# A new step order, 185 unread matmuls for 99, and the other order of ScalarE's waits, in a four-layer gated attention and expert stack on one core

## The chip, the core and the metric

One Trainium2 chip, one core. The metric is the device time of one execution in microseconds (us); the kernel before took 467.79 us (median of 3 runs, 467.69 to 468.42). The engines are PE (TensorE matmul; PEld its weight load), DVE (VectorE), ACT (ScalarE), POOL (GpSimd) and SP, which issues the DMAs.

## The reference, cut to what matters

```python
# x, ctx: (8, 128, 128) float32; eight tiles of 128 tokens x 128 features
x = x + tanh(g_xattn[0]) * _L0_xattn_ref(_layernorm(x), ctx, ctx, ...)   # decay-gated attention, 8 heads
x = x + tanh(g_ffn[0])   * _L0_ffn_ref(_layernorm(x), Wg, W_in, W_out)   # 8 experts, top 2, capacity 320, GELU
x = x + tanh(g_xattn[1]) * _L1_xattn_ref(_layernorm(x), ctx, W, b)       # linear, plus a mean over ctx
x = x + tanh(g_ffn[1])   * _L1_ffn_ref(_layernorm(x), ...)               # 16-bit quantised gated FFN
x = x + tanh(g_xattn[2]) * _L2_xattn_ref(_layernorm(x), ctx, ...)        # masked, then cross attention, 16 heads
x = x + tanh(g_ffn[2])   * _L2_ffn_ref(_layernorm(x), ...)               # 8 experts, top 2, SiLU
x = x + tanh(g_xattn[3]) * _L3_xattn_ref(_layernorm(x), ctx, ctx, ...)   # cross attention, 16 heads
x = x + tanh(g_ffn[3])   * _L3_ffn_ref(_layernorm(x), ...)               # 8 small experts and a shared one
return x
```

In the quantised FFN each `act_qdq` needs the maximum over the whole tensor before the next product can begin.

## The kernel before

All of it is one program with x kept in SBUF. The work is cut into 662 steps, each a stage and a tile: `("x0_score", 5)` is the scores of layer 0's attention for tile 5. Stages of layer 0's attention begin with x0, of its experts with f0, of layer 1 with x1 and f1, of layer 2 with x2, a (masked attention), b (cross attention) and f2, of layer 3 with x3, c and f3. Attention stages run over eight tiles; expert stages over 16 pairs of expert and half of the tokens.

The order is written out by hand as numbers: the table `PLACE` (line 86) gives each step its place, and `schedule()` (line 135) sorts by it. Each engine's block walks the same list and emits what its part of a step is, so an engine does its work in the order of the list, and waits on semaphores for the others. PSUM has eight banks; `Banks` hands them out in the order of the list, in turn, and keeps for each bank one semaphore that counts the fillings and one that counts the emptyings. A buffer that is used by turns (`% 2`) makes its writer wait until the reader of two tiles ago has done: that is the wait for room.

Table `WARM` (line 171) names steps ahead of which PE runs matmuls whose result nobody reads; they keep PE busy. They write into the bank that the step itself is about to fill, and stand ahead of all waits of the step but the one for that bank:

```python
for _ in range(WARM.get((stage, b), 0)):
    u = banks.take(pe, stage, b, psum_units(stage, b)[0])
    one(u, identb[:, :], maskT[:, :, :].rearrange("p h q -> p (h q)"))
```

In the profile they are `L730 MATMUL psum<-maskT,identb 128x512 bf16`; 99 of them are in the program, and in the changed kernel the helper's line is L736.

On ACT most steps empty a bank into SBUF, with `copy_free` (line 1118) or an exponential or an activation. Each needs the wait for the bank to be filled (`banks.get`), and those with a buffer by turns also the wait for room:

```python
elif stage == "x0_value":
    if b >= 2:
        banks.filled(act_, "x0_back", b - 2, "u")
    copy_free(stage, b, "u", avT0[:, b % 2, :, :], ...)
```

An ACT instruction carries one wait; when a step writes two, the other becomes an instruction of the sequencer ahead of it (EVENT_SEMAPHORE). Which of the two stands alone is seen in the section on the change.

Stages that are named below: `x0_value` and `x0_back` (lines 847 to 863 on PE: product with the values, and transposes back), then POOL's power in `x0_back` (line 716); `f0_t` (transpose of z, ACT's copy and 16-bit copy, POOL's `zTl`, line 672); `f0_up` (12 matmuls of 512 columns), `f0_cut` (ACT L1182, POOL L667), `f0_down` (24 matmuls of 128 columns); `f0_count`, which ends a chain of small DVE instructions of the router; `x1_t`, `x1_out`, `f1_z`, `f1_t`, two steps of layer 1 for each tile; `f1_scale`, `f1_gate`, `f1_prod`, `f1_out`, the four maxima over everything; `w8`, the transposes of the quantised weights; `f1_down`, the last product of the quantised FFN.

Of the kernel before, what the change touches and what calls it, by code (L numbers as in the profile page):

```python
# [15 lines left out]
P = 128  # L16
# [111 lines left out]
    "c_wt": [586, 599, 604, 618, 628, 631, 639, 646], "c_wo": [592, 603, 608, 623, 630, 635, 644, 648],  # L128
    "f3_z": [594, 612, 622, 626, 640, 641, 649, 652], "f3_t": [606, 615, 625, 632, 645, 650, 653, 654],
    "f3_route": [636, 655], "f3_up": [638, 657], "f3_gt": [643, 658], "f3_gate": [647, 659], "f3_down": [651, 660],  # L130
    "f3_back": [656, 661],
}


# [130 lines left out]
def gated_stack(nc, t):  # L265
    order = schedule()
    with ExitStack() as ctx:
# [69 lines left out]
        w1 = late[:, 0:2 * D]  # L337
# [1468 lines left out]
```

## Time and profile before

| | before |
|---|---|
| median of 3 runs | 467.79 us |
| the profiled execution, its own time | 468.9 us |
| its span | 467.1 us |
| mean granted TensorE clock | 0.944 of 2.4 GHz |
| busy in the span | PE 388.7 us, DVE 374.5, ACT 312.1, POOL 233.7 |

The span is what the trace covers, 1.8 us less than the execution's own time. Busy time on PE is that of pipelined matmuls: each row's time reaches past the start of the next one, so the distance of two starts says what a matmul costs. The column of the granted clock has no record before 32.8 us and shows 1.00 there. A row of the chain of waits gives the piece of the path, not the instruction's whole time.

### The profile page before, as it was taken

Reading aid. Unit: us, or ns where it says so; the run is one execution under the profiler, and the core shown is the slowest. Engines: PE = TensorE matmul, PEld = TensorE weight load, DVE = VectorE, ACT = ScalarE, POOL = GpSimd, SP = SyncE. Lnnn points to the kernel's source line nnn. Section 1 sums busy time; section 2 is a strip of 40 time slices with the busy share of each in tenths; the row PEclk is TensorE's granted clock in tenths of the full one; section 3 lists DMA queues with packets and bytes.
Section 4 is the critical chain, followed back from the end, with each engine's and each line's share of the span. In section 5 each row is a group of like instructions: output and inputs, shape, how many; then the busy total and the mean of one; then the engine's idle time right before and its main releaser. Section 6 shows DMA issues by size and latency. Waiting matters only on the chain.

```text
span 467.1 us, 11432 instructions
## 1 busy us (share of the span) xinstructions
PE 388.7 (83%) x4179; PEld 257.0 (55%) x4210; DVE 374.5 (80%) x1061; ACT 312.1 (67%) x662; POOL 233.7 (50%) x325
## 2 busy tenths in 40 slices
PE   3777767699999887028999989888999999899985
PEld 2655444457566543008566667665656667667442
DVE  7448979976989877989867888989888879887842
ACT  2459769565555267533998979877558568999660
POOL 7316898836667589704455521234775756211100
PEclk9999986799999899557999999999999999999999
DMA  7960000560000000000000000000000000000001
GB/s 230 225 46 19 1 2 0 195 151 2 2 1 1 1 1 1 0 0 2 1 1 3 2 2 3 3 1 3 1 1 1 2 1 4 2 3 3 1 1 46
DMA packets 26003, 11.30 MB, mean 24 GB/s; under 512 B 16358, under 2 KB 22876, under 8 KB 25948
## 3 DMA queue, kind: packets, MB, share of 16 engines
q1 hardware_dynamic: 25948, 10.56, 9.3%
q8 instruction: 35, 0.57, 0.5%
q14 instruction: 20, 0.16, 0.1%
HBM read 10.03 MB, written 0.52 MB: 23 GB/s over the span
## 4 chain that ended last, share of the span: by engine, by line
PE 47%; DVE 30%; ACT 10%; issue 7%; POOL 5%; DMA 1%; DVEq 0%; SPq 0%; ACTq 0%
PE psum L730 14%; PE psum L916 6%; DVE qs L1724 4%; POOL work L667 3%; ACT phase L1290 3%; PE psum L901 3%; PE psum L902 3%; PE psum L903 3%; DVE work L1612 2%; PE psum L1006 2%; ACT phase L1121 2%; DVE at L1624 2%; DVE stats L1331 2%; PE psum L952 2%; PE psum L1096 2%
## 5 line engine op out<-in xcount | busy, mean ns | idle before, releaser
L586 POOL TENSOR_TENSOR rstd<-mv,mhalf 128x1 f32<-128x1 f32 x88 | 48.5, 555 | 102.0 <-DVE mv L1333 101.6
L667 POOL TENSOR_TENSOR work<-work 128x512 f16<-128x512 f32 x64 | 74.4, 1186 | 42.4 <-ACT work L1182 42.4
L1724 DVE TENSOR_REDUCE qs<-psum 128x4 f16<-128x512 f32 x96 | 59.6, 688 | 7.8 <-PE psum L1006 7.4
L1121 ACT ACTIVATE phase<-psum 128x1024 f16<-128x1024 f16 (+2 forms) x60 | 50.7, 867 | 8.5 <-PE psum L730 5.3
L1235 ACT ACTIVATE work<-psum 128x512 f32<-128x512 f32 x64 | 37.4, 595 | 25.8 <-PE psum L903 23.0
L1182 ACT ACTIVATE work<-work 128x512 f16<-128x512 f32 x64 | 37.7, 627 | 22.8 <-DVE work L1612 16.1
L1290 ACT ACTIVATE phase<-psum 128x512 f32<-128x512 f32 x96 | 49.8, 617 | 1.5 <-PE psum L730 1.4
L916 PE MATMUL psum<-wout,work 128*128 128x128 f16 x768 | 49.0, 222 | 1.9 <-POOL work L667 1.7
L916 PEld LDWEIGHTS psum<-wout,work 128*128 128x128 f16 x768 | 45.6, 99 | 7.8 <-POOL work L667 3.6
L901 PE MATMUL psum<-zTh,split 128*128 128x512 f16 x128 | 49.8, 389 | 0.1
L902 PE MATMUL psum<-zTl,split 128*128 128x512 f16 x128 | 49.6, 387 | 0.0
L903 PE MATMUL psum<-zTh,split 128*128 128x512 f16 x128 | 49.5, 387 | 0.0
L1612 DVE TENSOR_TENSOR work<-work,psum 128x512 f32<-128x512 f32 x64 | 41.9, 680 | 8.3 <-ACT work L1235 7.2
L1624 DVE SCALAR_TENSOR_TENSOR at<-psum,gate,at 128x128 f32<-128x128 f32 x112 | 31.2, 340 | 6.4 <-PE psum L916 6.1
L1121 ACT ACTIVATE zT<-psum 128x128 f32<-128x128 f32 x64 | 17.6, 288 | 23.0 <-PE psum L743 22.8
L648 POOL TENSOR_SCALAR_AFFINE_SELECT phase<-phase 128x512 f32<-128x512 f32 x32 | 19.2, 630 | 17.0 <-ACT phase L1290 17.0
L730 PE MATMUL psum<-phase,late 128*32 128x128 f32 x768 | 26.3, 276 | 0.2
L730 PE MATMUL psum<-maskT,identb 128*128 128x512 bf16 x74 | 24.5, 414 | 2.0 <-DVE t L1534 1.4
L1339 DVE TENSOR_SCALAR z<-x,mv,rstd 128x128 f32<-128x128 f32 x64 | 22.6, 364 | 1.7 <-POOL rstd L586 1.6
L743 PE MATMUL psum<-ident,z 128*128 128x128 f32 x64 | 19.0, 321 | 5.3 <-DVE z L1339 4.5
L730 PEld LDWEIGHTS psum<-phase,late 128*32 128x32 f32 x768 | 19.3, 109 | 4.1 <-issue 1.3
L903 PEld LDWEIGHTS psum<-zTh,split 128*128 128x128 f16 x128 | 12.8, 100 | 15.9 <-issue 1.4
(334 smaller groups left out, 939.5 us busy)
## 6 DMA issues: line engine op xcount, KB each, us to landing
stage_f<-in_L_ffn_W_in SPq DMA_DIRECT2D x1, 2048.0 KB, 8.5
stage_f<-in_L_ffn_w SPq DMA_DIRECT2D x1, 2048.0 KB, 8.7
x<-in_x SPq DMA_DIRECT2D x1, 512.0 KB, 4.2
c<-in_ctx SPq DMA_DIRECT2D x1, 512.0 KB, 5.4
w<-in_L_ffn_W SPq DMA_DIRECT2D x2, 256.0 KB
out<-x SPq DMA_DIRECT2D x8, 64.0 KB, 1.6
phase<-in_L_ffn_w_up SPq DMA_DIRECT2D x1, 192.0 KB
phase<-in_L_ffn_w_gate SPq DMA_DIRECT2D x1, 192.0 KB
```

Of the source, the lines that this page charges most:

```text
L586: ch.do(pool.tensor_tensor(rstd[:, col:col + 1], mv[:, col, 1:2], mhalf[:, 0:1], ALU.pow), sem("rstd_ready"))
L667: ch.do(pool.tensor_tensor(hidl[:, n % 2, k, :], act[:, n % 2, k, :], hidh[:, n % 2, k, :], ALU.subtract), sem("hid_low"))
L730: return mm_(out, a, b_, start=True, stop=True)
L901: mm_(u, winh[stage[:2]][:, e, f:f + P], xh, start=True, stop=False)
L902: mm_(u, winh[stage[:2]][:, e, f:f + P], xl, start=False, stop=False)
L903: last = mm_(u, winl[stage[:2]][:, e, f:f + P], xh, start=False, stop=True)
L916: last = mm_(u[:, j * D:(j + 1) * D], h_[:, n % 2, k, j * P:(j + 1) * P], wout16[:, w_, e, k, :], start=(k == 0 and i == 0), stop=(k == 1 ...
L1121: ch.do(A(out, view(u), ACT.Copy), banks.freed(stage, b, name))
L1290: ch.do(A(pT[:, n % 2, j, :, :], u, ACT.Exp, scale=scale), banks.freed(stage, b, f"t{j}"))
L1612: ch.do(tt(act[:, n % 2, k, :], act[:, n % 2, k, :], u, ALU.mult), free_of(stage, b, f"g{k}"))
L1624: ch.do(stt(acc[:, bb, :], ps, s, acc[:, bb, :], ALU.mult, ALU.add), fr)
L1724: ch.do(v.tensor_reduce(groups(qs[:, b, :, 3 * DA:3 * DA + 1], 4)[:, j], u, AX.X, ALU.max, negate=True), free_of(stage, b, f"s{j}"))
```

## The change

1. `PLACE` has other numbers for most steps. Each engine still does the same instructions, at other places of its queue.
2. `WARM` has 185 unread matmuls in place of 99, by stretch: layer 0's attention 37 for 21; from `f0_t` to the first `f0_down` 31 for 8; from `x1_t` to `f1_scale` and `w8` 46 for 29; from `f1_gate` to `f1_down` 24 for 10; in stages x2, a and b 24 for 17; in f2 2 for 3; in x3 and c 8 for 5; in f3 13 for 6.
3. On ACT the wait for the filled bank is written ahead of the wait for room, in every step that has both.

```diff
-    "x0_stack": [37, 38, 44, 50, 59, 64, 72, 79], "x0_score": [40, 41, 46, 56, 63, 70, 78, 88],
+    "x0_stack": [37, 38, 44, 49, 57, 63, 68, 75], "x0_score": [39, 42, 48, 54, 61, 67, 74, 80],
...
 WARM = {
-    ("x0_stack", 0): 1, ("x0_stack", 5): 5, ("x0_stack", 6): 2, ("x0_score", 0): 1, ("x0_score", 1): 1,
-    ("x0_score", 2): 1, ("x0_score", 3): 2, ("x0_score", 4): 1, ("x0_score", 5): 2, ("x0_score", 6): 1,
-    ("x0_score", 7): 1, ("x0_back", 0): 1, ("x0_back", 4): 1, ("x0_back", 5): 1, ("f0_t", 0): 2, ("f0_t", 1): 2,
-    ("f0_t", 3): 2, ("f0_t", 7): 1, ("f0_count", 0): 1, ("w8", 2): 6, ("x1_t", 3): 1, ("x1_t", 4): 4,
-    ("x1_t", 5): 2, ("x1_t", 6): 1, ("x1_t", 7): 2, ("x1_out", 1): 3, ("x1_out", 2): 2, ("f1_t", 0): 2,
-    ("f1_t", 5): 1, ("f1_t", 6): 1, ("f1_t", 7): 4, ("f1_gate", 0): 5, ("f1_prod", 0): 1, ("f1_out", 0): 4,
...
+    ("x0_stack", 0): 3, ("x0_back", 0): 2, ("x0_score", 2): 1, ("x0_stack", 4): 1, ("x0_value", 3): 3,
+    ("x0_score", 4): 3, ("x0_value", 4): 4, ("x0_back", 3): 1, ("x0_score", 5): 2, ("x0_value", 5): 4,
+    ("x0_stack", 7): 1, ("x0_value", 6): 2, ("x0_back", 5): 1, ("x0_back", 6): 1, ("x0_value", 7): 7,
+    ("x0_back", 7): 1, ("f0_t", 2): 1, ("f0_t", 3): 3, ("f0_t", 4): 6, ("f0_t", 5): 3, ("f0_up", (0, 0)): 3,
+    ("f0_t", 6): 1, ("f0_t", 7): 1, ("f0_route", 0): 1, ("f0_up", (1, 0)): 5, ("f0_count", 0): 6,
+    ("f0_down", (0, 0)): 1, ("x1_t", 1): 2, ("x1_out", 1): 1, ("x1_out", 2): 2, ("w8", 0): 1, ("x1_t", 3): 3,
+    ("x1_out", 3): 1, ("x1_t", 4): 1, ("x1_out", 4): 2, ("f1_t", 0): 7, ("f1_t", 1): 1, ("x1_t", 6): 3,
+    ("x1_t", 7): 5, ("x1_out", 7): 1, ("f1_t", 2): 2, ("f1_t", 3): 3, ("f1_t", 4): 4, ("f1_t", 5): 1, ("f1_t", 6): 2,
+    ("f1_scale", 0): 3, ("w8", 2): 1, ("f1_gate", 0): 8, ("f1_prod", 0): 4, ("f1_out", 0): 3, ("f1_down", 0): 8,
...
-            def copy_free(stage, b, name, out, view):
+            def copy_free(stage, b, name, out, view, room=None):
                 u = banks.get(act_, stage, b, name)
+                if room is not None:
+                    act_.wait_ge(*room)
                 ch.do(A(out, view(u), ACT.Copy), banks.freed(stage, b, name))
...
                 elif stage == "x0_value":
-                    if b >= 2:
-                        banks.filled(act_, "x0_back", b - 2, "u")
-                    copy_free(stage, b, "u", avT0[:, b % 2, :, :], lambda u: u[:, 0:2 * P].rearrange("p (g q) -> p g q", g=2))
+                    copy_free(stage, b, "u", avT0[:, b % 2, :, :], lambda u: u[:, 0:2 * P].rearrange("p (g q) -> p g q", g=2),
+                              banks.filled_at("x0_back", b - 2, "u") if b >= 2 else None)
...
                 elif stage in ("f0_up", "f2_up"):
                     for k in range(2):
+                        u = banks.get(act_, stage, b, f"a{k}")
                         if n >= 2:
                             act_.wait_ge(sem("hid_low"), 2 * (n - 2) + k + 1)
-                        u = banks.get(act_, stage, b, f"a{k}")
```

The same is done in `f0_cut`, `x0_stack`, `x0_score`, `x0_back`, the `again`, `exp` and `av` stages of the three attentions, and `f3_down`. The three places that the prediction speaks of most:

PE between the last two tiles of layer 0's attention and the first expert product. Before, from the scores of tile 7 (`maskT,identb` at L832 is a real one, the mask) to the first `f0_up` (L901):

```order
L832 MATMUL psum<-maskT,identb 128x512 x2
L836 MATMUL psum<-phase 128x128 x8
L730 MATMUL psum<-phase 128x128 x8
L730 MATMUL psum<-split,work 32x128 x8
L861 MATMUL psum<-ident,phase 128x128 x2
L730 MATMUL psum<-maskT,identb 128x512 x2
L743 MATMUL psum<-ident,z 128x128 x3
L767 MATMUL psum<-ident,late 128x128 x2
L730 MATMUL psum<-wB,b1c 2x128
L901 MATMUL psum<-zTh,split 128x512
```

Of the change, the same piece from the router's transpose (L787) on; the lines are six higher:

```order
L787 MATMUL psum<-ident,router 128x8
L736 MATMUL psum<-maskT,identb 128x512 x7
L736 MATMUL psum<-split,work 32x128 x8
L736 MATMUL psum<-maskT,identb 128x512
L867 MATMUL psum<-ident,phase 128x128 x2
L749 MATMUL psum<-ident,z 128x128 x2
L736 MATMUL psum<-maskT,identb 128x512
L749 MATMUL psum<-ident,z 128x128
L736 MATMUL psum<-maskT,identb 128x512 x3
L749 MATMUL psum<-ident,z 128x128
L736 MATMUL psum<-maskT,identb 128x512 x6
L749 MATMUL psum<-ident,z 128x128
```

Seven unread matmuls now stand ahead of tile 7's `x0_value`, and the transposes of z for tiles 0 to 2 (L749), which were earlier in the queue, stand behind its `x0_back`, with unread ones between them.

PE at the router's count in layer 0's experts. Before:

```order
L903 MATMUL psum<-zTh,split 128x512
L730 MATMUL psum<-maskT,identb 128x512
L730 MATMUL psum<-oh,ones 128x128
L730 MATMUL psum<-oh,tri 128x128
L916 MATMUL psum<-wout,work 128x128 x24
```

Of the change:

```order
L909 MATMUL psum<-zTh,split 128x512
L736 MATMUL psum<-maskT,identb 128x512 x6
L736 MATMUL psum<-oh,ones 128x128
L736 MATMUL psum<-oh,tri 128x128
L736 MATMUL psum<-maskT,identb 128x512
L922 MATMUL psum<-wout,work 128x128 x24
```

Six stand ahead of the count in place of one, and one more ahead of the first `f0_down`.

ACT at the scores of layer 0's attention, with the waits; the last name in the brackets is the one that the ACTIVATE itself carries, a name ahead of it belongs to the sequencer's instruction. Before, tile 2 (exponential of bank 0) and tile 3's stack:

```order
L1202 ACTIVATE split<-psum 128x512 [waits bank0_full,bank4_full]
L1202 ACTIVATE split<-psum 128x512 [waits bank1_full]
L1155 ACTIVATE phase<-c 128x8x16
L1156 ACTIVATE phase<-c 128x8x16
L1121 ACTIVATE phase<-psum 128x256 [waits bank4_full]
L1121 ACTIVATE phase<-psum 128x1024 [waits bank5_full,bank3_full]
```

Of the change, the same stages:

```order
L1209 ACTIVATE split<-psum 128x512 [waits bank3_full,bank0_full]
L1209 ACTIVATE split<-psum 128x512 [waits bank1_full]
L1129 ACTIVATE phase<-psum 128x1024 [waits bank2_full,bank4_full]
L1129 ACTIVATE phase<-psum 128x1024 [waits bank5_full]
L1129 ACTIVATE phase<-psum 128x256 [waits bank6_full]
```

Before, the bank that is to be emptied (0, 5) is waited for by the sequencer's instruction and the room by the ACTIVATE; now it is the other way round (the ACTIVATE waits for 0 and 4, the banks that it empties). What is written last stands alone.

## Rows read from the trace of the kernel before

**Rows 1.** The page, first part: busy us, share of the span, instructions.

```profile
PE 388.7 (83%) x4179; PEld 257.0 (55%) x4210; DVE 374.5 (80%) x1061; ACT 312.1 (67%) x662; POOL 233.7 (50%) x325
```

**Rows 2.** Busy time by stretch: us, each engine's busy us, granted clock, DMA, GB/s.

```profile
67.00:77.00 10.00, 7.51 (x34) 3.26 (x35) 7.29 (x25) 6.71 (x20) 8.28 (x11) 0.50 0.00 1
...
87.40:94.20 6.80, 6.16 (x34) 4.40 (x35) 6.49 (x15) 1.82 (x3) 3.90 (x4) 0.50 1.00 346
94.20:151.60 57.40, 56.44 (x514) 36.17 (x513) 47.99 (x121) 32.20 (x58) 35.16 (x33) 1.00 0.12 28
...
159.10:162.50 3.40, 3.40 (x16) 2.40 (x14) 2.99 (x13) 1.00 (x4) 2.02 (x4) 0.50 0.00 0
...
186.40:217.10 30.70, 8.78 (x33) 6.96 (x34) 27.40 (x50) 12.25 (x15) 11.36 (x8) 0.50 0.00 0
217.10:320.00 102.90, 95.47 (x1503) 67.68 (x1515) 85.00 (x248) 87.73 (x208) 41.62 (x74) 1.00 0.01 2
```

**Rows 3.** Chain of waits, single unread matmuls in it: start us, us, what.

```profile
30.75 0.43 PE psum L730
...
62.09 0.22 PE psum L730
```

**Rows 4.** Timeline of PE from tile 6 of `x0_value` to the first `f0_up`.

```profile
62.45 0.64 PE L730 MATMUL psum<-split,work 128*32 128x128 f32 x16
...
67.40 1.08 PE L730 MATMUL psum<-split,work 128*32 128x128 f32 x16 [2.00 <-DVE t L1534]
69.04 0.69 PE L861 MATMUL psum<-ident,phase 128*128 128x128 f32 x2 [0.55 <-ACT phase L1121]
69.52 1.06 PE L730 MATMUL psum<-maskT,identb 128*128 128x512 bf16 x2
...
74.12 0.61 PE L901 MATMUL psum<-zTh,split 128*128 128x512 f16 x1
```

**Rows 5.** Chain of waits, ACT behind PE: one wait, then two (first, last).

```profile
16.22 0.31 PE psum L743
16.55 0.29 ACT zT L1121
...
41.73 0.68 PE psum L730 x16
42.49 0.31 ACT phase L1121
...
458.03 3.65 PE psum L1096 x8
...
461.76 0.79 ACT t L1313
```

**Rows 6.** Timeline of POOL between tile 7 of `x0_back` and the first `f0_down`.

```profile
71.17 1.64 POOL L716 TENSOR_TENSOR hr<-hv,mhalf 128x8 f32<-128x8 f32 x1 [0.94 <-DVE hv L1528]
...
73.30 0.45 POOL L672 TENSOR_TENSOR zTl<-zT,zTh 128x128 f16<-128x128 f32 x1
74.54 0.56 POOL L586 TENSOR_TENSOR rstd<-mv,mhalf 128x1 f32<-128x1 f32 x1 [0.79 <-DVE mv L1333]
...
86.75 2.28 POOL L667 TENSOR_TENSOR work<-work 128x512 f16<-128x512 f32 x2
```

**Rows 7.** Timeline of PE at `f0_count` and the first two `f0_down`.

```profile
88.05 0.81 PE L730 MATMUL psum<-oh,ones 128*128 128x128 f32 x2 [3.61 <-DVE oh L1363]
...
89.14 2.74 PE L916 MATMUL psum<-wout,work 128*128 128x128 f16 x24
...
95.55 1.50 PE L916 MATMUL psum<-wout,work 128*128 128x128 f16 x24
```

**Rows 8.** Timeline of PE in layer 1, up to `f1_scale` and `f1_up`.

```profile
158.09 0.33 PE L743 MATMUL psum<-ident,z 128*128 128x128 f32 x1 [1.68 <-DVE z L1339]
...
164.40 0.39 PE L929 MATMUL psum<-w1T,cmeanB 128*128 128x128 f32 x2
...
168.67 0.49 PE L730 MATMUL psum<-ident,mx 128*128 128x128 f32 x2 [0.19 <-DVE mx L1637]
169.21 1.24 PE L730 MATMUL psum<-maskT,identb 128*128 128x512 bf16 x5
...
171.55 0.67 PE L730 MATMUL psum<-c,w8T 128*128 128x512 f32 x1 [0.78 <-ACT w8T L1121]
```

**Rows 9.** Timeline of DVE, the first half of the quantised input ready.

```profile
170.56 0.47 DVE L1649 TENSOR_SCALAR c<-c 128x512 f32<-128x512 f32 x1
```

**Rows 10.** Timeline of PE at `f1_out` and `f1_down`.

```profile
208.29 0.80 PE L730 MATMUL psum<-ident,mx 128*128 128x128 f32 x2 [7.80 <-DVE mx L1692]
211.62 5.49 PE L952 MATMUL psum<-w8T,split 128*128 128x128 f32 x24 [2.54 <-DVE split L1702]
```

More of the change, by code:

```diff
@@ L128 @@
[L128 to L131, printed above, removed]
[19 rows of a table added]
+    "a_kv": [259, 262, 264, 271, 277, 278, 286, 312], "a_stack": [269, 272, 273, 279, 283, 293, 301, 321],
+    "a_max": [275, 281, 284, 294, 297, 306, 317, 326], "a_again": [280, 287, 291, 299, 308, 320, 330, 342],
@@ new lines @@
+    "a_exp": [282, 290, 296, 303, 314, 325, 337, 350], "a_av": [288, 295, 304, 315, 324, 340, 352, 361],
+    "b_kv": [289, 300, 310, 327, 328, 347, 354, 367], "a_back": [292, 302, 311, 329, 334, 349, 358, 368],
+    "a_wt": [298, 309, 318, 335, 345, 362, 372, 379], "a_wo": [305, 316, 333, 338, 351, 369, 377, 384],
+    "a_norm": [313, 322, 339, 346, 359, 375, 381, 389], "b_qt": [319, 331, 343, 355, 366, 382, 387, 416],
+    "b_q": [323, 336, 348, 360, 380, 385, 392, 424], "b_stack": [332, 344, 356, 365, 390, 396, 398, 431],
@@ L132 @@
+    "f3_route": [636, 655], "f3_up": [639, 656], "f3_gt": [643, 657], "f3_gate": [647, 659], "f3_down": [651, 660],
+    "f3_back": [658, 661],
 }
@@ L1176, in _ @@
                     n = up_turn[stage[:2] + "_up", b]
-                    if n >= 2:
-                        banks.filled(act_, *list(down_turn)[n - 2], "u")
                     for k in range(2):
                         banks.emptied(act_, stage[:2] + "_up", b, f"g{k}")
+                        if n >= 2 and k == 0:
+                            banks.filled(act_, *list(down_turn)[n - 2], "u")
                         ch.do(A(hidh[:, n % 2, k, :], act[:, n % 2, k, :], ACT.Copy), sem("hid_high"))
@@ L1190, in _ @@
                 elif stage == "x0_stack":
-                    if b >= 2:
-                        banks.filled(act_, "x0_score", b - 2, "s1")
-                    copy_free(stage, b, "qk", qk0[:, b % 2, :, :], lambda u: as16(u).rearrange("p (s q) -> p s q", s=8))
+                    copy_free(stage, b, "qk", qk0[:, b % 2, :, :], lambda u: as16(u).rearrange("p (s q) -> p s q", s=8),
+                              banks.filled_at("x0_score", b - 2, "s1") if b >= 2 else None)
                     copy_free(stage, b, "am", am[:, b % 2, :, :], lambda u: as16(u).rearrange("p (s q) -> p s q", s=8))
                 elif stage == "x0_score":
-                    if b >= 2:
-                        banks.filled(act_, "x0_value", b - 2, "u")
                     for j in range(2):
                         u = banks.get(act_, stage, b, f"e{j}")
+                        if b >= 2 and j == 0:
+                            banks.filled(act_, "x0_value", b - 2, "u")
                         ch.do(A(dec[:, b % 2, j, :, :], u.rearrange("p (h q) -> p h q", h=4), ACT.Exp), banks.freed(stage, b, f"e{j}"))
                 elif stage == "x0_value":
-                    if b >= 2:
-                        banks.filled(act_, "x0_back", b - 2, "u")
-                    copy_free(stage, b, "u", avT0[:, b % 2, :, :], lambda u: u[:, 0:2 * P].rearrange("p (g q) -> p g q", g=2))
+                    copy_free(stage, b, "u", avT0[:, b % 2, :, :], lambda u: u[:, 0:2 * P].rearrange("p (g q) -> p g q", g=2),
+                              banks.filled_at("x0_back", b - 2, "u") if b >= 2 else None)
                 elif stage == "x0_back":
+                    u = banks.get(act_, stage, b, "u")[:, 0:2 * P].rearrange("p (g j r) -> p g j r", g=2, j=4)
                     if b >= 2:
                         act_.wait_ge(sem("hv_ready"), b - 1)
-                    u = banks.get(act_, stage, b, "u")[:, 0:2 * P].rearrange("p (g j r) -> p g j r", g=2, j=4)
                     ch.do(A(sq[:, b % 2, :].rearrange("p (g j d) -> p g j d", g=2, j=4), u[:, :, :, 0:D0], ACT.Square), sem("sq_ready"))
@@ L1276, in _ @@
                     n = pt_turn[stage[0], b]
-                    if n >= 2:
-                        banks.filled(act_, pt_users[n - 2][0][0] + "_exp", pt_users[n - 2][1], "t3")
-                    copy_free(stage, b, "q", q2T[:, n % 2, :, :], lambda u: as16(u)[:, 0:4 * P].rearrange("p (s q) -> p s q", s=4))
+                    copy_free(stage, b, "q", q2T[:, n % 2, :, :], lambda u: as16(u)[:, 0:4 * P].rearrange("p (s q) -> p s q", s=4),
+                              banks.filled_at(pt_users[n - 2][0][0] + "_exp", pt_users[n - 2][1], "t3") if n >= 2 else None)
                 elif stage in ("a_exp", "b_exp", "c_exp"):
@@ L1283, in _ @@
                     n = pt_turn[m, b]
-                    if n >= 2:
-                        banks.filled(act_, *pt_users[n - 2], "av")
                     scale = {"a": P ** -0.5, "b": P ** -0.5, "c": DA ** -0.5}[m]
@@ L1289, in _ @@
                         u = banks.get(act_, stage, b, f"t{j}").rearrange("p (h q) -> p h q", h=4)
+                        if n >= 2 and j == 0:
+                            banks.filled(act_, *pt_users[n - 2], "av")
                         ch.do(A(pT[:, n % 2, j, :, :], u, ACT.Exp, scale=scale), banks.freed(stage, b, f"t{j}"))
@@ L1292, in _ @@
                     n = pt_turn[stage[0], b]
+                    u = banks.get(act_, stage, b, "av").rearrange("p (j q) -> p j q", j=4)
                     if n == 0:
```

38 lines of the change are left out of this document (17 added, 21 removed), and 51 rows, old and new, of tables (PLACE, WARM).

## The prediction

> **What bounds the kernel now.** I read the busy shares first: PE is busy 83% of the span, DVE 80%, ACT 67%, POOL 50% [rows 1]. That names no bound, as an average over stages with different limits. So next the windows [rows 2], for two things: where PE is full, and where its clock is low. From 94.2 to 151.6 us PE is busy 56.44 of 57.40 us at the full clock (1.00, 2.4 GHz): what PE gains ahead of 94.2 is carried to 151.6. The granted clock is 0.50 (1.2 GHz) in four stretches, 67.0 to 77.0, 87.4 to 94.2, 159.1 to 162.5 and 186.4 to 217.1. In the fourth PE is busy 8.78 of 30.7 us; at the other three it had stood idle just before (2.00, 3.61 and 1.68 us, [rows 4, 7, 8]). Then the price of the change's main material: an unread matmul takes 0.43 us on the path at the low clock and 0.22 at the full one [rows 3]. It costs this only where PE has no idle time in front of the next real matmul, and it can pay more, where it keeps the clock up. Last the chain of waits for the seams between engines, and the timelines of PE, POOL and DVE at the places where unread matmuls were added.
>
> At this place one rule weighs against what I do. The Trainium skill (Perfetto Trace Analysis, section Identifying the Most-Contended Engine) says that matmul busy share is a poor measure of the distance to the roofline and that the share of weight loads is a good one. By it PE, with 36.17 of 57.40 us of weight loads [rows 2], would have room in that stretch. I do not follow it for this question: the windows count 0.96 us of idle PE in 57.40, and an engine in order without gaps passes a delay on. What the rule would make of the time is the third rival.
>
> **The change part by part.** The sum is made against the profiled execution, 468.9 us; the median of the runs, 467.79, is 1.1 below it, and the forecast is given on the median.
>
> (a) ACT's order of waits. Where an ACT step waits for one semaphore it starts 0.02 us after PE's end (16.22 + 0.31 = 16.53, then 16.55); where it has a second wait and the bank's is the sequencer's own instruction, 0.08 us (42.41 to 42.49; 461.68 to 461.76) [rows 5]. Such steps lie 19 times on the chain, between 42.49 and 461.76. Now the bank's wait rides on the ACTIVATE and the room's, long satisfied, stands ahead. 19 × 0.06 = **−1.1 us**. Ends: nothing, if the room is the later one or another engine is as late; −1.8, if as many steps again are just off the chain (I take half of them).
>
> (b) First tiles of layer 0's attention. The unread matmuls of scores 0 and 1 go. The first, from 30.75, is on the chain at the low price, 0.43 [rows 3]; the second has ACT's work in front of it, so I take half of its 0.43. **−0.6**; ends −0.2 and −0.9. The two more in `x0_stack` 0 and two in `x0_back` 0 stand where PE waits for DVE and POOL; they are free while those are late. If that cover is gone they cost 0.43 each, which rival 1's side of the range holds.
>
> (c) Tile 7 and the clock. Before, PE waits 2.00 us for DVE ahead of tile 7's `x0_value`, then does it in 1.08 us; tile 6 took 0.64 [rows 4], and the low clock runs from 67.0 [rows 2]. Seven unread matmuls fill this gap: 7 × 0.22 = 1.5 us, less than 2.00, so they delay nothing. If the clock stays up, `x0_value` gives 0.44, and the two transposes behind it, by the same ratio, some 0.2: **−0.6**; ends 0 and −0.8. What is late next is POOL: it starts tile 7's power at 71.17 after 0.94 us idle. The transposes of z of tiles 0 to 2 now come after tile 7's `x0_back`, so three more `zTl` of 0.45 fall into POOL's stretch up to the end of the first `f0_cut`, 86.75 + 2.28 = 89.03 [rows 6]. That is 1.35, of which the 0.79 us idle ahead of the `rstd` at 74.54 takes most: **+0.6**; ends 0 and +1.3.
>
> (d) Start of the experts. Before, PE is idle 3.61 us ahead of the router's count at 88.05, the clock falls to 0.50 at 87.4, and the first `f0_down`, 24 matmuls, takes 2.74 us where the next takes 1.50 [rows 7]. From 89.14 to 94.2 PE works without a gap at half clock: 5.06 us of work that needs 2.53 at the full clock. The start itself is held by POOL's first half, ready at 89.03, and stays. Eleven unread matmuls (five at `f0_up` (1,0), six at the count) take 11 × 0.214 = 2.35 of the 3.61 us and keep PE busy. **−2.5**, carried on by the full PE. Ends: 0, if the clock falls as before, and −3.1, if POOL's half comes sooner too. Ahead of it, 16 unread matmuls stand between tile 7's `x0_back` and the first `f0_up`, 16 × 0.214 = 3.4 us; with six transposes of 0.11 (half of the 0.229 of such a matmul at the low clock, [rows 10]) that is 4.1 against 4.6 us before (the transposes' end at 69.5 to the first `f0_up` at 74.1, [rows 4]): free, but at the full clock only. (0.214 is half of the low clock's 0.43.)
>
> (e) Layer 1. From `x1_t` 0 to `f1_scale` there are 44 unread for 23. PE waits there (1.68 us idle ahead of the transpose at 158.09), and DVE's maximum is what `f1_scale` waits for at 168.67 [rows 8]. Sixteen unread stand behind the last `x1_out`: 3.4 us, with six transposes of 0.11 4.1, against 3.9 between the end of the last `x1_out` at 164.8 and 168.67, so 0.2 late, and as much again for earlier tiles: **+0.4**. Ends: −1.0, if the fall of the clock at 159.1 for 3.4 us goes too and what it held up (half of it, 1.7) partly counts; +0.8. At `w8` 2, five unread (1.24 us from 169.21) keep ACT's copy waiting; `f1_up` starts at 171.55 behind it [rows 8], while DVE has its input ready at 170.56 + 0.47 = 171.03 [rows 9]. With one unread for six it starts at 171.1: **−0.45**. `f1_gate`'s eight for five end in PE's idle time: nothing.
>
> (f) `f1_down`. Before, PE is idle 2.54 us and runs 24 matmuls at the low clock from 211.62, 5.49 us or 0.229 each; the clock came back at 217.1, 5.5 us after PE's work became dense [rows 10, 2]. Eight unread now run from 208.29 + 0.80 = 209.1, 8 × 0.43 = 3.4 us, so the real ones start at 212.5, 0.9 late. If the clock takes the same 5.5 us from 209.1 it is up at 214.6: nine matmuls at 0.229 and fifteen at 0.114 end at 216.3 against 217.1; one more unread at tile 2 costs 0.21. **−0.6**. Ends: +1.1 (no earlier clock) and −1.3.
>
> (g) The rest: stages x2, a, b, x3, c and f3 have 45 unread for 28, f2 one less. Up to `f3` they stand in windows where PE is 95.47 of 102.9 us busy and ACT 87.73 [rows 2]. The 9 more up to `f3` would cost 9 × 0.22 = 2.0, if all were on the path; PE has 7% idle there and waits for ACT, so I take half, **+1.0**; ends 0 and +2.0. The seven more in f3 stand at idle PE: nothing. The other moves of `PLACE` have no row that prices them; I take nothing for them, and give them two rivals.
>
> Sum: −1.1 −0.6 −0.6 +0.6 −2.5 +0.4 −0.45 −0.6 +1.0 = −3.25 us, which gives 465.6 for an execution like the profiled one and **464.5 us** on the median.
>
> **The rivals.**
> 1, slower. The clock falls all the same while tile 7 waits for DVE: the seven unread wait for the bank that they write; where its last reader is late, they run at the end of the gap, and the first part of it is idle as before. Then −0.6 of (c) and −2.5 of (d) are gone, and the 16 unread ahead of `f0_up` cost 0.43 each: 16 × 0.43 + 6 × 0.23 = 8.3 us for 4.6, 3.7 more, of which the gap ahead of the count takes 3.61 − 2.35 = 1.3. −3.25 + 3.1 + 2.4 = +2.25: **470.0**. It decides from a granted clock of 0.50 over 69 to 77. For it: the clock did fall in that gap before, at about 67 [rows 2]. Against: the gap was empty then, and is now filled to three quarters.
> 2, about as before. The new order of the attention stages puts on PE or ACT a wait that the old one had not. Four tiles that each come 1 us later behind a full ACT (87.73 of 102.9) make +4 with the sum's −3.25: **468.3**. For it: most steps move, and a queue that runs in order waits wherever a step comes ahead of its input; against: PE is the fuller engine there and its work is the same.
> 3, the experts' gain isn't carried. If an engine other than PE sets the pace from 94.2 to 151.6, (d)'s 2.5 us are lost: −0.75, **467.0**. For it: DVE is busy 47.99 of the 57.40 us, and for weight loads see above. Against: PE's 56.44 [rows 2]. The Trainium skill's rule above would have it so.
> 4, the order gains more. From 217.1 to 320 PE is idle 7.4 us, ACT 15.2 and DVE 17.9 [rows 2]. If the new places close some 4 us of such waits there and in the stages like it: −7.25, **460.5**. For it: no engine is full there, so there is something to close. Against: PE can give no more than its 7.4.
> 5, (a) does nothing, since the wait that stands alone is hidden behind the instruction before, or the profile's 0.06 us belongs to something else: **465.6**, within the forecast's own range, 462.5 to 466.8, and counted there.
>
> **How the numbers follow.** Forecast 0.50, rival 1 0.10, rival 2 0.13, rival 3 0.05, rival 4 0.22. The forecast's bounds, added up as independent, are about 2 us either way. The range from 458.8 to 468.8 takes in rivals 2 to 4 and leaves out rival 1 and the far tail of rival 4, under 2 in 10. A measurement of this kernel tells a difference of 0.2%, 0.9 us, from none: same is 466.9 to 468.7. Rival 1 and a third of rival 2 are slower, half of rivals 2 and 3 are the same: slower 0.14, same 0.10, faster 0.76.
>
> **What the changed profile would show.** Right: granted clock 1.00 from 67 to 94; tile 7's `x0_value` at 0.64; the first `f0_down` at 1.50; PE gapless from there on and the end of that stretch some 3 us earlier; ACT starting 0.02 behind PE in steps with room; `f1_up` behind DVE, not behind ACT's w8T; the clock back about 5.5 us after 209. Wrong: 0.50 in the seventies (rival 1); the stretch from `f2` back to 217 longer than before (rival 2), or shorter by several us (rival 4); the first `f0_down` at 1.50 and the last no earlier (rival 3).

## The result, and the profile after

463.08 us median (462.91 to 464.70, 4 runs) against 467.83 (467.69 to 468.42, 4 runs): ratio 0.9918, 95% interval 0.9897 to 0.9940, 4.75 us less. The profiled execution took 464.7 us, 4.2 less than that of before, with a span of 462.6 for 467.1. Forecast were 464.5 us and a range of 458.8 to 468.8; the sum was 3.25 us, so a third of the gain is missing in it. The parts were much further off than the sum. The ratios of all runs leave out an execution that is over 1.5% above the fastest of its kernel; there is one, of 469.33 us, in `no_warm_f0`.

The page, first part, for [rows 1]:

```profile
PE 405.2 (88%) x4296; PEld 261.2 (56%) x4296; DVE 382.7 (83%) x1061; ACT 313.3 (68%) x662; POOL 234.7 (51%) x325
```

PE has 86 unread matmuls more and is busy 16.5 us longer. But DVE, with the same 1061 instructions, is busy 8.2 us longer. Nothing was added to it: some of the same instructions last longer. That is the first clue to what follows.

The windows, for [rows 2] (same columns):

```profile
67.00:77.00 10.00, 9.76 (x49) 4.94 (x48) 9.30 (x21) 9.08 (x25) 9.41 (x13) 0.91 0.01 2
77.00:87.40 10.40, 9.17 (x43) 5.04 (x43) 8.59 (x19) 8.05 (x15) 9.18 (x12) 0.84 0.38 119
87.40:94.20 6.80, 6.80 (x67) 4.44 (x65) 6.46 (x18) 2.78 (x6) 2.49 (x3) 1.00 1.03 316
94.20:151.60 57.40, 54.17 (x505) 35.00 (x504) 48.97 (x120) 31.81 (x58) 38.52 (x36) 1.00 0.07 12
...
159.10:162.50 3.40, 3.40 (x25) 2.49 (x24) 3.23 (x10) 1.96 (x7) 3.18 (x5) 1.00 0.00 0
...
186.40:217.10 30.70, 11.88 (x58) 8.21 (x59) 27.46 (x55) 12.36 (x17) 10.65 (x8) 0.61 0.00 1
```

The clock is up where it was low, at 67 to 94 and at 159, but for two short falls, and it comes back at 212.1 for 217.1. From 94.2 to 151.6 PE has 3.2 us idle where it had 1.0.

To see where the time went I set the ends of the same DVE instructions of two traces side by side. A column is a mark in the program (the norm floor after the first scores; the last x of layer 0's attention; the first `f0_down` taken up; x of the first and second half of layer 0's experts; the last `part` of layer 1; the last x of layer 1's FFN; the last tile of attention b; x of layer 2's experts; the last x of attention c; the span). First row in us from the span's start, the others as difference to it. These are worked out from the traces, one execution each:

```
                 scores  x0 end  1st down  f0 half  f0 end  x1 end  f1 end  b end   f2 end  c end   span
before            38.12   73.90    94.58   123.95   155.09  168.41  223.24  346.51  398.12  443.35  467.10
after             -1.05   -3.24    -2.84    -5.44    -1.92   -1.12   -1.10   -7.13   -3.40   -4.43   -4.49
place_old_warm    -0.14   -2.52    -1.75    -4.55    -1.02   -0.44   +0.20   -4.13   -2.09   -3.24   -3.04
old_place_new_w.  +0.88   +4.51    +3.68    +2.57    +2.40   +2.05   +1.50   +0.58   +0.47   +1.19   +4.81
waits_only        +0.37   -0.41    -0.40    -0.69    -0.85   -0.78   -0.89   -1.03   -1.18   -1.76   -0.18
attention2_alone  +1.12   +0.47    +0.48    -0.63    -0.80   -1.15   +0.67   -4.47   -2.90   -3.49   -3.63
split2_later      -0.80   -3.24    -3.96    -6.27    -3.93   -5.00   -4.32  -10.61   -6.86   -7.82   -7.87
```

The changed kernel is 5.44 us ahead in the middle of layer 0's experts, has 4.3 of it gone again by the end of layer 1, and wins most of what is left in layer 2. Neither of the last two was in the sum at anything like its size.

Traces differ by single stretches of 3.41 us at half clock that come in one and not in another. An estimate of what one costs is half its length, 1.7 us, where PE sets the pace. `after` has one from 348.67 to 352.08, which the otherwise like run with the old waits (`after_old_waits`) has not: between the marks b end and f2 end it takes 55.3 us and that run 53.8. Another, from 311.12 to 314.54, stands in both, and not in the kernel before, `place_old_warm` or `attention2_alone`. So no weight is put on a difference under 1.7 us in a span, nor on the end of `waits_only`'s row. Early marks are no firmer: at the first scores `before_split2_early`, which is the kernel before up to there, is 0.53 us behind it, and `attention2_alone` 0.75 behind `waits_only`, which is the same program up to there.

### The profile page after: what moved, and what is told of

The parts are those of the page before. It is cut to its first block, busy times and chain, and to the rows that moved or that the text cites. A ratio compares the mean times of both kernels' runs of the same rounds, so it can differ in the third digit from the quotient of the medians.

```text
span 462.6 us, 11634 instructions
## 1 busy us (share of the span) xinstructions
PE 405.2 (88%) x4296; PEld 261.2 (56%) x4296; DVE 382.7 (83%) x1061; ACT 313.3 (68%) x662; POOL 234.7 (51%) x325
## 4 chain that ended last, share of the span: by engine, by line
PE 54%; DVE 31%; ACT 6%; issue 5%; POOL 1%; DMA 1%; DVEq 0%; SPq 0%
PE psum L736 15%; PE psum L922 6%; PE psum L907 5%; PE psum L908 5%; PE psum L909 5%; DVE qs L1727 5%; DVE stats L1334 3%; DVE z L1342 3%; DVE at L1627 2%; PE psum L1054 2%; DVE mv L1336 2%; PE psum L1012 2%; PE psum L1008 2%; PE psum L1102 2%; PE psum L998 2%
## 5 line engine op out<-in xcount | busy, mean ns | idle before, releaser
L673 POOL TENSOR_TENSOR work<-work 128x512 f16<-128x512 f32 x64 | 74.8, 1192 | 45.8 <-ACT work L1190 45.8
L736 PE MATMUL psum<-maskT,identb 128*128 128x512 bf16 x185 | 59.7, 413 | 2.7 <-DVE t L1537 2.3
L922 PE MATMUL psum<-wout,work 128*128 128x128 f16 x768 | 47.6, 219 | 3.5 <-POOL work L673 3.3
L922 PEld LDWEIGHTS psum<-wout,work 128*128 128x128 f16 x768 | 44.5, 98 | 9.7 <-POOL work L673 5.8
L736 PEld LDWEIGHTS psum<-maskT,identb 128*128 128x128 bf16 x185 | 19.1, 108 | 19.6 <-issue 7.7
L1342 DVE TENSOR_SCALAR z<-x,mv,rstd 128x128 f32<-128x128 f32 x64 | 27.8, 445 | 2.4 <-POOL rstd L592 2.3
L749 PE MATMUL psum<-ident,z 128*128 128x128 f32 x64 | 19.2, 319 | 4.0 <-DVE z L1342 3.9
```

Of the source, the lines that this page charges most:

```text
L673: ch.do(pool.tensor_tensor(hidl[:, n % 2, k, :], act[:, n % 2, k, :], hidh[:, n % 2, k, :], ALU.subtract), sem("hid_low"))
L736: return mm_(out, a, b_, start=True, stop=True)
L922: last = mm_(u[:, j * D:(j + 1) * D], h_[:, n % 2, k, j * P:(j + 1) * P], wout16[:, w_, e, k, :], start=(k == 0 and i == 0), stop=(k == 1 ...
L1342: ch.do(ts(out, src, mv[:, b, 0:1], rstd[:, b:b + 1], ALU.subtract, ALU.mult), signal)
```

## The experiments

**Which of the three parts.** Four kernels: only the waits; the new order and waits with the old 99 unread matmuls; the old order with the new 185; the changed kernel with the old order of waits. The edits are a whole table or the whole of part 3. On the changed kernel, `place_old_warm` is, to show the first line of each:

```diff
-    ("x0_stack", 0): 3, ("x0_back", 0): 2, ("x0_score", 2): 1, ("x0_stack", 4): 1, ("x0_value", 3): 3,
...
+    ("x0_stack", 0): 1, ("x0_stack", 5): 5, ("x0_stack", 6): 2, ("x0_score", 0): 1, ("x0_score", 1): 1,
...
```

> The kernel before with ACT's order of waits alone. By the prediction's term (a): 19 steps on the chain by 0.06 us each, 1.1 us less than before (0.2%, 0 to -1.8). Rival: the 0.06 us are real at each step, but other engines are as late, so the gain is under 0.3 us. In the trace ACT starts 0.02 us behind PE in steps with a wait for room in either case.

Measured: 468.92 us, ratio 1.0003 (0.9987 to 1.0019).

> The changed kernel with the old order of ACT's waits. By term (a), 1.1 us slower than the changed kernel, -3.7 us against before. Rival: the new order is tuned around other waits, ACT is on 6% of its chain only, so under 0.4 us slower.

Measured: 463.65 us, ratio 0.9907 (0.9891 to 0.9923), like the changed kernel's 0.9918. Term (a) was 1.1 us; in the time of whole runs it is not there, either way. The seam itself is as forecast. The chain of waits of the changed kernel at its last such step, where before PE's end at 461.68 was followed by ACT at 461.76 [rows 5]:

```profile
454.67 2.59 PE psum L1102 x6
457.26 0.03 issue
457.28 0.79 ACT t L1316
```

And `waits_only` is about 1 us ahead at layer 2's marks and 1.76 at c's end. Its profiled execution then has PE at half clock, in a stretch where before there was none:

```profile
441.40:444.90 3.50, 3.50 (x5) 1.44 (x6) 1.25 (x5) 0.00 (x0) 0.55 (x1) 0.51 0.00 0
```

By the estimate above that gave the 1.7 us back. Its twelve executions go from 466.33 to 470.09. That the earlier ACT brings on such stretches more often is not shown by it; the run tells only that the saved 0.06 us are real in the trace and worth nothing in the median.

> The changed kernel with the old table of 99 unread matmuls. By the prediction (the unread matmuls keep the clock up at the start of the experts and at f1_down, 2.5 + 0.6 + 0.6 us, and cost 1.0 + 0.4): some 2.3 us slower than the changed kernel, -2.4 us against before. Rival, that the new order itself brings the gain in layer 0's attention and in stages a and b: within 1 us of the changed kernel. Told apart also by the granted clock in 65 to 95 us: 0.50 for some 10 us by the first, 1.00 by the second.

Measured: 466.16 us, ratio 0.9959 (0.9944 to 0.9974).

> The old order with the new table of unread matmuls and the new order of waits. By the prediction (most of the gain is the unread matmuls'): -3 us against before. Rival, that the unread matmuls are fitted to the gaps of the new order and here stand in front of late work: +1 us or more against before, with PE's unread matmuls delaying real ones in layer 1.

Measured: 473.17 us, ratio 1.0099 (1.0070 to 1.0128). By the medians the order alone brings 2.2 us, the unread matmuls alone cost 4.8, and both bring 4.7 (463.65, with the old waits). The two tables do not add: unread matmuls that fill gaps of one order stand ahead of late work in another. The first run fits the prediction, in time and in the clock (0.50 for 13.7 us between 65 and 95, in three stretches, for 6.8 in the changed kernel); in the second it had the wrong sign, and the rival the right one.

**Term (d), the start of the experts.**

```diff
-    ("f0_up", (1, 0)): 5, ("f0_count", 0): 6, ("f0_down", (0, 0)): 1,
```

> The changed kernel without the twelve unread matmuls at f0_up (1,0), f0_count and the first f0_down. Term (d) of the prediction: the clock falls in the gap ahead of the count and the first f0_down takes 2.7 us for 1.5; 2.5 us slower than the changed kernel, carried on because PE is full. Rival, that POOL and the new order's gaps (PE is idle 3.5 us between 94 and 156 in the changed kernel, 1.0 before) swallow it: the clock falls, but under 1 us is left at the end.

Measured: 465.16 us, ratio 0.9922 (0.9893 to 0.9952), nine executions from 462.02 to 468.62. The clock did fall, for one stretch of 3.41 us from 86.65; the first `f0_down` in its timeline of PE:

```profile
85.96 2.11 PE L922 MATMUL psum<-wout,work 128*128 128x128 f16 x24 [1.03 <-issue]
```

2.11 us for 1.50. At f0's middle it is 0.5 us behind the changed kernel, and stays so through to b. Against the run with the old waits it is 0.8, and against `no_warm_f1_down`, which is the changed kernel up to there, 0.9. So the twelve are worth 0.5 to 0.9 us, about a third of term (d), and nothing that the medians of whole runs can tell. Why so little is in `place_old_warm`, which has before's one at the count: its first `f0_down` is at full clock too,

```profile
88.00 1.52 PE L916 MATMUL psum<-wout,work 128*128 128x128 f16 x24
```

since there the low stretch (80.02 to 86.85) lies over `f0_up` and is over in time. The price that I took from [rows 7] was right, 1.50 for 2.74; most of it was the order's, not the unread matmuls'. The marks say the same: from the end of layer 0's attention to f0's middle the changed kernel gains 2.2 us on the kernel before, and `place_old_warm` 2.0.

**Term (c), tile 7.**

```diff
-    ("x0_value", 7): 7,
```

> The changed kernel without the seven unread matmuls ahead of tile 7's x0_value. By term (c) they keep the clock up: without them low from 65 to 75 us and 1 us slower at the first f0_down. Rival, since in the changed kernel they run before the gap (PE is idle 2.07 us behind them, and the clock falls for 3.41 us all the same): level, or 0.3 us faster at tile 7.

Measured: 463.73 us, ratio 0.9890 (0.9869 to 0.9912): level, the rival. The timeline of PE in the changed kernel:

```profile
60.87 1.68 PE L736 MATMUL psum<-maskT,identb 128*128 128x512 bf16 x7
62.49 0.70 PE L736 MATMUL psum<-split,work 128*32 128x128 f32 x16
65.26 0.54 PE L736 MATMUL psum<-maskT,identb 128*128 128x512 bf16 x1 [2.07 <-DVE t L1537]
```

The seven run ahead of the gap. The 2.00 us of [rows 4] were still there, but one step later: the unread matmul of tile 7's `x0_back` waits for its bank, which DVE's t of an earlier tile frees. The clock fell at 65.36 for 3.41 us; without the seven from 62.51 for 6.83 us, and tile 7 ends at the same time (+0.02 us). The timeline of PE without them:

```profile
62.20 1.16 PE L736 MATMUL psum<-split,work 128*32 128x128 f32 x16 [1.32 <-DVE split L1509]
65.20 0.61 PE L736 MATMUL psum<-maskT,identb 128*128 128x512 bf16 x1 [1.85 <-DVE t L1537]
```

So the seven do fill a gap, of 1.32 us, and `x0_value` takes 0.70 us with them and 1.16 without, as term (c) had it. But PE then waits for DVE until 65.2 in either case, and what was saved is idle time there. Part of that wait, 0.93 us, is new in the changed kernel: this DVE row takes 0.17 us in the kernel before. The timelines of DVE and POOL:

```profile
63.27 1.10 DVE L1528 SCALAR_TENSOR_TENSOR nrm<-nrm 128x8 f32<-128x8 f32 x1
```

```profile
63.20 1.16 POOL L660 TENSOR_TENSOR split<-stage_f,split 128x512 f16<-128x512 f32 x1
```

**The rest of layer 0's attention.** `place_old_warm` is 2.5 us ahead at its end (`waits_only` 0.4), and no term held the order's part of it. Two guesses:

```diff
 split0_back
-"split0": [36, 72, ...
+"split0": [52.5, 72, ...
 f0_t_back
-"f0_t": [89, 90, 91, ...
+"f0_t": [56.5, 75.5, 82.5, ...
```

> The changed kernel with the first split0 step (POOL's 1.2 + 0.7 us) back behind x0_back 1, as before. Theory: layer 0's attention is a loop of DVE and POOL's power, 1.65 us for each tile, and POOL has little room in it; so the attention ends 0.5 to 1 us later. Rival: the loop is DVE's and PE's; nothing to see at the attention's end (within 0.2 us).

Measured: 464.20 us, ratio 0.9898 (0.9874 to 0.9922). At the attention's end it is 0.45 us behind the changed kernel, just under what was expected; through the experts (0.4 us ahead at their middle, in single executions) nothing is left. POOL's 1.9 us in the loop cost about 0.5, where four kernels that are alike up to there differ by 0.33.

> The changed kernel with f0_t of tiles 0 to 2 (transpose, ACT's two copies, POOL's zTl 0.43 us) back inside layer 0's attention. Prediction's term (c): that saves the 0.6 us behind tile 7 that it counted as a loss. Theory now: each of them costs its 0.43 us in POOL's loop and more by the z that DVE makes for it, so tile 7 ends 0.5 to 1.5 us later and the start of the experts is level or later.

Measured: 471.82 us, ratio 1.0070 (1.0046 to 1.0094): 7.6 us at the attention's end, not 0.5 to 1.5. Most of them come in two steps, 3.3 us at tile 2 (its x ends at 54.11 for 50.51, tile 1's at 46.28 for 46.02) and 3.6 more at tile 6 (76.61 for 68.65). The timeline of PE shows a cause at each, and neither is POOL's 0.43 us:

```profile
45.17 0.33 PE L749 MATMUL psum<-ident,z 128*128 128x128 f32 x1 [2.48 <-DVE z L1342]
...
69.62 2.62 PE L736 MATMUL psum<-maskT,identb 128*128 128x512 bf16 x7 [3.36 <-DVE t L1537]
72.17 1.08 PE L736 MATMUL psum<-split,work 128*32 128x128 f32 x16
```

At the first PE stands 2.48 us before the moved transpose, since DVE makes that z only later in its own queue. At the second, since each moved step shifts the turn of the eight banks for all that come after, the seven unread matmuls ahead of tile 7's `x0_value` get a bank that is not yet free. They wait 3.36 us for DVE's t and then take 2.62 us themselves, ahead of real work: this is rival 1's mechanism, in a kernel where it did happen. So the run says what a transposition ahead of its input and a shifted bank cost, not what `zTl` costs in POOL's loop. That stays open, and so does most of what the order gained in this attention.

**Where 4 us were lost between 124 and 168.** DVE's longer rows lie there. The timelines of DVE and POOL of the changed kernel:

```profile
149.88 1.16 DVE L1342 TENSOR_SCALAR z<-x,mv,rstd 128x128 f32<-128x128 f32 x1
```

```profile
149.79 1.16 POOL L660 TENSOR_TENSOR split<-stage_f,split 128x512 f16<-128x512 f32 x1
```

Most z rows last 0.30 to 0.35 us. Of 72 such rows six last over 450 ns before, 4.4 us together, and thirteen after, 11.7 us; in both kernels POOL is busy beside them for nearly all of their time. In layer 1 and the experts' end alone (118 to 168 us) sixteen z rows are busy 9.6 us for 5.4, about what was lost there. In the changed kernel POOL's `split2` steps come during layer 1's norms, and `work` (L673) beside two more z rows (1.17 us at 137.43, 1.18 at 141.66).

```diff
-    "split2": [170, 179, 195, 203, 218, 238, 255, 433],
+    "split2": [236.5, 239.5, 241.2, 241.4, 242.2, 242.4, 255, 433],
```

> The changed kernel with the first six split2 steps (ACT's copy, POOL's subtraction of 1.16 us) moved from the end of layer 0's experts and layer 1 to between f1_up and f1_prod, where POOL is idle. Theory: in the changed kernel three of DVE's z rows last 1.16, 0.86 and 1.27 us for 0.3, exactly as long as POOL's split2 runs beside them, and PE waits 1.25 and 1.16 us for POOL's hid_low behind two more; so f1_scale comes 2 to 3 us earlier and the kernel is that much faster. Rival: DVE's w8 steps, which the new order has later too, fill the time: under 0.5 us.

Measured: **460.78 us**, ratio 0.9833 (0.9811 to 0.9856), 7.6 us under the kernel before as measured beside it (468.38) and 2.3 under the changed kernel by the medians (4.0 by the two ratios, each against its own runs of before). At the end of layer 1 it is 3.9 us ahead of the changed kernel, but 0.8 of that stands already at f0's middle, ahead of the first moved step; 3.1 is the move's, where 2 to 3 were expected. ACT's copy moved along with POOL's subtraction, and the two weren't tried apart. One detail was wrong: PE's two waits for POOL are still there,

```profile
143.11 1.51 PE L922 MATMUL psum<-wout,work 128*128 128x128 f16 x24 [1.25 <-POOL work L673]
...
147.69 1.51 PE L922 MATMUL psum<-wout,work 128*128 128x128 f16 x24 [1.16 <-POOL work L673]
```

so they do not come from `split2`. DVE is full there. One window, 134 to 150 us, before, after and with `split2` later:

```profile
134.00:150.00 16.00, 15.68 (x148) 10.39 (x148) 14.64 (x37) 9.53 (x19) 10.33 (x11) 1.00 0.00 1
```

```profile
134.00:150.00 16.00, 12.77 (x125) 8.50 (x123) 15.52 (x36) 7.76 (x15) 10.75 (x11) 1.00 0.00 1
```

```profile
134.00:150.00 16.00, 13.49 (x136) 9.07 (x134) 15.08 (x38) 6.34 (x13) 9.49 (x9) 1.00 0.00 1
```

Before PE is full (15.68 of 16) and DVE not; after it is DVE (15.52) and PE waits. In the third the two z rows beside `work` are still 1.17 and 1.19 us. They may be what holds DVE; moving them wasn't tried.

The same the other way round, on the kernel before:

```diff
-"split2": [200, 213, 218, 219, 228, 231, 236, 271],
+"split2": [172.5, 178.5, 196.5, 200.5, 228, 231, 236, 271],
```

> The kernel before, and of the change only the places of the first four split2 steps (from behind the middle of layer 1 to where the changed kernel has them). Theory from the run with split2 later: POOL's 1.16 us subtractions hold up DVE's z rows of layer 1 one for one and delay hid_low, so layer 1 ends 1.5 to 2.5 us later and two or three z rows last about 1.1 us. Rival, that moving them helped there only because of the changed order around: within 0.5 us of the kernel before.

Measured: 473.06 us, ratio 1.0099 (1.0071 to 1.0127): 4.0 us slower by the medians (469.04 beside it), 4.6 by the ratio, 3.7 by the trace. But not where it was expected: layer 1 ends only 0.6 us later (two z rows of 0.89 and 1.13). The other 3.1 us come behind it, in the quantisation. Without those three steps at 167 to 170, POOL reaches its later rows sooner, and they fall on DVE's four TENSOR_SCALAR of 512 columns. The timeline of DVE before, then in this run, and POOL's in this run:

```profile
169.91 0.61 DVE L1647 TENSOR_SCALAR c<-zT,q_inv 128x512 f32<-128x512 f32 x1
170.56 0.47 DVE L1649 TENSOR_SCALAR c<-c 128x512 f32<-128x512 f32 x1
170.95 0.50 DVE L1647 TENSOR_SCALAR c<-zT,q_inv 128x512 f32<-128x512 f32 x1
171.49 0.47 DVE L1649 TENSOR_SCALAR c<-c 128x512 f32<-128x512 f32 x1
```

```profile
170.52 0.97 DVE L1647 TENSOR_SCALAR c<-zT,q_inv 128x512 f32<-128x512 f32 x1
171.53 1.20 DVE L1649 TENSOR_SCALAR c<-c 128x512 f32<-128x512 f32 x1
172.65 1.31 DVE L1647 TENSOR_SCALAR c<-zT,q_inv 128x512 f32<-128x512 f32 x1
173.99 3.03 DVE L1649 TENSOR_SCALAR c<-c 128x512 f32<-128x512 f32 x1
```

```profile
171.29 1.16 POOL L684 TENSOR_SCALAR_AFFINE_SELECT sel<-sel 16x1024 f16<-16x1024 f16 x1
172.51 1.16 POOL L687 TENSOR_SCALAR_AFFINE_SELECT sel<-sel 16x1024 f16<-16x1024 f16 x1
173.76 1.20 POOL L691 TENSOR_TENSOR sel<-sel 16x512 f16<-16x512 f16 x1
174.93 0.66 POOL L661 TENSOR_TENSOR wout<-wout 128x256 f16<-128x256 f32 x1
175.55 2.47 POOL L654 TENSOR_TENSOR split<-stage_f,split 128x512 f16<-128x512 f32 x1
```

Four rows of 2.05 us take 6.51. POOL's own `split` takes 2.47 for 1.16 there, so both pay. In the kernel before the same four DVE rows lie beside POOL's three `rows` (L677), and there it is POOL that pays: they take 2.47 us together, 1.82 in this run, where they come earlier.

The Trainium skill (SBUF — State Buffer, section SBUF: two separate sides: the shared pair of ports is "an exclusive lock, not a bandwidth split") says that VectorE in a two-port mode and GpSimd keep each other out for a whole instruction. The rows agree in part: a 0.30 us row lasts as long as the POOL instruction beside it, 1.16 for 1.16. But in the kernel before and the changed one 30 z rows lie for over 0.15 us beside POOL's `rstd` (128x1, 0.55 us), and none of them is over 0.35. So it seems to take a POOL row over a whole tile (`split`, `work`, `zTl`), not any POOL row. That it is the ports, and not something else that the two engines share, the runs don't show: they show the rows' times, and that moving the POOL steps moves them.

**Term (f), f1_down.**

```diff
-    ("f1_down", 0): 8,
```

> The changed kernel without the eight unread matmuls ahead of f1_down. Term (f): the low clock lasts till some 217 in place of 212, f1_down's last tile ends 0.6 us later. Rival: the real ones start 0.9 us earlier and win, so 0.3 to 0.9 us faster. Third: DVE's update of x (one tile each us) sets the pace, and neither is seen.

Measured: 465.88 us, ratio 0.9928 (0.9901 to 0.9955). In the trace it is 0.4 us ahead of the changed kernel at the end of x1 and 0.9 behind at the end of f1, so 1.3 us are lost between, with the low clock 27.31 us long for 23.89: the first theory, and twice its size. By the medians it is 2.2 us over the run with the old waits and 2.8 over the changed kernel; its trace has one more low stretch, from 438.03. The gain of the eight over the kernel before is another matter, below.

**Layer 2's attentions alone.**

```diff
 on the kernel before with the new waits: places and unread matmuls of x2, a and b from the change
-    "x2_z": [248, 251, 252, 255, 263, 264, 272, 276],
+    "x2_z": [246.5, 248.5, 250.5, 253.5, 258.5, 265.5, 270.5, 285.5],
...
```

> The kernel before (with the new order of waits), and of the change only the places and unread matmuls of layer 2's two attentions (stages x2, a, b). In the changed kernel b ends 6 us more ahead than f1 did, and f2 gives 2 to 3 of it back. Theory, that the order there gains by itself: 3 to 5 us less than before. Rival, that the gain is that of a stage which starts differently, and is not to be had alone: under 1 us.

Measured: 466.93 us, ratio 0.9970 (0.9954 to 0.9987), 1.4 us less; in the trace 3.6 from the end of f1 to that of f2 (+0.67 to -2.90), after 1.8 us lost in `f1_down`, beside which the moved steps begin. The changed kernel has 2.3 in the same place, or 4.0 by the estimate for the low stretch at 348.67; the run with the old waits, which lacks that stretch, has 4.4. Places and unread matmuls of these stages were moved together, so the two gain by themselves, in the time of the whole less than the 3 to 5 us expected. Which of the two does it is not shown.

## Why the prediction came out right, and where its steps missed

- The bound. That PE is full from 94.2 to 151.6 was true before and untrue after: in the second half of the experts DVE took over. The step that failed is "carried on by the full PE", which assumed that the change leaves DVE's durations alone. Rival 3 had the right engine, with 2.5 us; 3.5 us were lost between f0's middle and its end. Up to f0's middle the gain had been carried (5.44 us ahead).
- (a), -1.1: the seam shrank from 0.08 to 0.02 us as forecast; the time did not (1.0003).
- (b), -0.6: not shown either way. Old table against new in the new order is 0.9 us at the first scores (-0.14 against -1.05), but one program differs there by 0.5 to 0.75 us between two traces.
- (c), -0.6 and +0.6: the first missed by its wait. The seven unread matmuls kept the clock up over `x0_value` (0.70 us for 1.16), but PE waited for DVE right behind it, and tile 7 ended no earlier. The clock fell right behind that wait, for 3.41 us and not ten. The +0.6 for POOL's three `zTl` was not measured.
- (d), -2.5: 1.24 us at the first `f0_down`, full clock from there: right in the trace, but only 0.5 to 0.9 belongs to the twelve unread matmuls, and the rest comes with the order.
- (e), +0.4: missed the most. Between f0's middle and x1's end +4.3, of which 3.1 go with the place of the `split2` steps; the rest stays open, and the z rows beside `work` are a candidate. The term's own count was off by one, too: fifteen unread matmuls and not sixteen stand behind the last `x1_out`, 3.2 us, so by its own prices tile 7 was not late. The sub-term of `w8` was right: `f1_up` now starts behind DVE, and from DVE's maximum (0.47 us earlier than before) to its first work on the product (0.99 earlier) 0.5 us less.

```profile
168.19 0.49 PE L736 MATMUL psum<-ident,mx 128*128 128x128 f32 x2 [0.18 <-DVE mx L1640]
...
170.53 4.99 PE L736 MATMUL psum<-c,w8T 128*128 128x512 f32 x11 [1.31 <-DVE c L1652]
```

- (f), -0.6: the PE side was as worked out and more, the DVE side was left out. Where [rows 10] have one row of 24 from 211.62 to 217.1, the changed kernel has

```profile
207.88 3.62 PE L736 MATMUL psum<-maskT,identb 128*128 128x512 bf16 x8
211.29 1.91 PE L958 MATMUL psum<-w8T,split 128*128 128x128 f32 x12
213.04 0.38 PE L736 MATMUL psum<-maskT,identb 128*128 128x512 bf16 x1
213.25 2.17 PE L958 MATMUL psum<-w8T,split 128*128 128x128 f32 x18
```

which is the clock back at 212.1, 4.3 us after the unread ones began. But DVE takes up the first tile exactly 1.0 us earlier (213.58 for 214.58), which is f1's lead already, and the last one 1.1: DVE's updates set the pace there, and against the lead at x1's end (1.12) nothing was gained. Nor was it for nothing: where new places stand beside `f1_down` without the eight, the same stretch gets longer, by 0.6 (`place_old_warm`), 1.3 (`no_warm_f1_down`) and 1.8 us (`attention2_alone`). The term had no such cost.
- (g), +1.0: wrong sign. From f1's end to f2's it is -2.3 (with two low stretches in it that the kernel before has not), and -4.4 in the run with the old waits. Rival 4 is what happened there, at about its 4 us.
- Rival 2's time has a slip: -3.25 + 4 is +0.75, which gives 468.5 and not 468.3. Nothing hangs on it.
- So the total came out right by luck: 4.3 us lost between f0's middle and x1's end, in no term and 3.1 of it by where `split2` stands, stood against some 4 us that rival 4 had and about 2 that the order gained in layer 0's attention, which nobody had.

## What to carry to other kernels

When an edit moves steps of one engine and another's busy time grows with the same count of instructions, look for rows of one tile whose mean has grown, and set them beside POOL: a bound on DVE can come from what POOL does at the same time. Moving six POOL steps out of a DVE-bound stretch gave 2.3 to 4.0 us more, where all of this change gave 4.75. A table of unread matmuls belongs to one order; change the order and it has to be made anew, and one that is to fill a gap must write a bank that is free when the gap begins. Where the bank's reader is the late one, the unread matmul waits as well and then stands ahead of real work (3.36 and 2.62 us above).

## What the hardware showed that I had not expected

A TENSOR_SCALAR of 128x128 on DVE takes 0.30 to 0.35 us alone and up to 1.27 in layer 1 beside a POOL instruction over a whole tile, but no longer than alone beside one of 128x1; one of 128x512 took 3.03 for 0.47. The granted clock falls for single stretches of 3.41 us at places that differ between traces of kernels that are alike there (348.67 in the changed kernel and not with the old waits; 451.88 in `no_warm_f0` and not in the changed kernel). By an estimate these make most of the spread: of nine executions of `no_warm_f0` the fastest took 462.02 us at a mean clock of 0.963 and the slowest 468.62 at 0.948, which is four such stretches, 6.8 us at 1.7 each.
